# Transposing DMAs in place of TensorE transposes, and a normalisation on GpSimd

**Profiler page.** One profiled execution on the slowest core, in us unless ns is written; L12 is line 12 of the kernel. 1 busy time (PEld: TensorE's weight loads), 2 busy tenths in 40 slices (PEclk: granted clock), 3 DMA queues, 4 the chain that ended last, 5 costly groups with the idle time before them and its releaser, 6 DMA issues.

```text
span 744.4 us, 11004 instructions; the slowest of 8 cores (741.1 to 744.4 us)
## 1 busy us (share of the span) xinstructions
PE 631.8 (85%) x3711; PEld 341.7 (46%) x3767; DVE 291.2 (39%) x678; ACT 252.7 (34%) x445; POOL 141.9 (19%) x270
## 2 busy tenths in 40 slices
PE   0874375679789789889999999999999999999992
PEld 0853255345555655534444444444444444444441
DVE  4443776838787787300030020020021053433343
ACT  1031764766776765500030020020011043333333
POOL 1200004400000000057434424429521000000000
PEclk9997776989999999999999999999999999999997
DMA  7999636993543330359999779889999269999994
GB/s 195 193 149 173 246 114 163 215 189 115 201 168 114 129 128 2 143 80 165 150 210 164 101 157 144 110 150 160 154 172 270 65 171 319 304 312 303 301 316 164
DMA packets 59389, 131.72 MB, mean 177 GB/s; under 512 B 11747, under 2 KB 44964, under 8 KB 54180
## 3 DMA queue, kind: packets, MB, share of 16 engines
q0 software_dynamic: 42176, 42.48, 42.2%
q1 hardware_dynamic: 17158, 88.52, 35.2%
HBM read 129.26 MB, written 44.06 MB: 233 GB/s over the span
## 4 chain that ended last, share of the span: by engine, by line
PE 78%; DVE 11%; issue 6%; ACT 2%; another core or an unknown queue 1%; DMA 0%; SPq 0%; DVEq 0%; ACTq 0%
PE pffn L603 26%; PE pffn L629 22%; PE pff L540 7%; PE pconv L500 4%; PE pffn L610 4%; DVE n2fm L767 2%; PE ptr L519 2%; DVE ya L850 2%; PE pax L524 1%; PE psq L436 1%; PE pconv L505 1%; DVE bnst L748 1%; ACT ya L1007 1%; PE ptr L476 1%
## 5 line engine op out<-in xcount | busy, mean ns | idle before, releaser
L603 PE MATMUL pffn<-lbuf,n2fm 128*128 128x512 bf16 x878 | 193.1, 379 | 2.2 <-DVE fst L887 1.2
L399 POOL DMA_DIRECT2D lbuf<-wk x192 | 102.4, 616 | 402.9 <-PE pff L540 185.9
L603 PEld LDWEIGHTS pffn<-lbuf,n2fm 128*128 128x128 bf16 x896 | 87.6, 98 | 107.2 <-issue 1.7
L629 PE MATMUL pffn<-w,n2fm 128*128 128x512 bf16 x503 | 112.3, 379 | 0.4
L907 DVE TENSOR_SCALAR_CACHE_REDUCE fst<-pffn 128x512 f32<-128x512 f32 x32 | 22.1, 692 | 207.1 <-PE pffn L614 206.6
L1035 ACT ACTIVATE fjunk<-fst 128x512 bf16<-128x512 f32 x32 | 20.2, 630 | 206.4 <-DVE fst L907 206.3
L629 PEld LDWEIGHTS pffn<-w,n2fm 128*128 128x128 bf16 x512 | 50.0, 98 | 60.5
L540 PE MATMUL pff<-lbuf,n2fm 128*128 128x512 bf16 x253 | 56.1, 379 | 1.3 <-DVE fst L887 1.1
L629 PE MATMUL pffn<-lbuf,n2fm 128*128 128x512 bf16 x249 | 56.2, 379 | 0.4
L850 DVE SCALAR_TENSOR_TENSOR ya<-xb,ds,pconv 128x512 f32<-128x512 f32 x64 | 47.1, 736 | 19.7 <-PE pconv L500 13.1
L1051 ACT ACTIVATE fr<-fr,nbf,rsf 128x1024 f32<-128x1024 f32 x32 | 37.1, 1230 | 34.8 <-DMA fr<-f_scr 31.9
(11 more groups left out here) (190 smaller groups left out, 679.5 us busy)
## 6 DMA issues: line engine op xcount, KB each, us to landing
lbuf<-wk POOLq DMA_DIRECT2D x192, 128.0 KB, 11.5
xb<-u SPq DMA_DIRECT2D x8, 2048.0 KB, 10.2
x_scr<-xb SPq DMA_DIRECT2D x8, 2048.0 KB, 7.0
f_scr<-fst SPq DMA_DIRECT2D x40, 256.0 KB, 6.6
x1a<-x_scr SPq DMA_DIRECT2D x5, 2048.0 KB, 10.4
fr<-f_scr SPq DMA_DIRECT2D x8, 1280.0 KB, 10.9
y<-x1a SPq DMA_DIRECT2D x20, 512.0 KB, 6.4
w<-wk POOLq DMA_DIRECT2D x64, 128.0 KB, 10.7
```

The costliest lines, as they stand in the source:

```text
L399: g.dma_start(out=lbuf[:, 512 * f:512 * f + 512], in_=wk[P * f:P * f + P, col0:col0 + 512]).then_inc(d_w[f], 16)
L603: i = t.matmul(out=pffn[t2][:, :], lhsT=fmcol(f, t2), rhs=lbuf[:, 512 * f:512 * f + 512], start=(f == 0), stop=False)
L629: t.matmul(out=pffn[n % 8][:, :], lhsT=fmcol(f, t2), rhs=wsrc[:, 512 * f:512 * f + 512], start=(f == 0), stop=False)
```

**Old kernel.**

- time, median of 3 runs: 745.24 us
- profiled execution: time; span of its slowest core: 746.06 us; 744.4 us
- busy: TensorE, VectorE, ScalarE: 631.8, 291.2, 252.7 us
- 200 to 240 us (loop): TensorE, VectorE, ScalarE busy of 40 us: 34.64, 32.89, 27.77 us
- 200 to 240 us: granted TensorE clock, DMA share: 0.96, 0.44
- 360 to 745 us (behind the loop): TensorE busy of 385 us: 368.97 us

**Task.**

```python
x = x + _layernorm(_L0_attn_ref(_layernorm(x), ...))   # S4: causal convolution along the 4096 features, plus D * u
x = x + _layernorm(_L0_ffn_ref(_layernorm(x), ...))    # x @ kernel + bias + two LoRA terms

# _L0_attn_ref: K is the S4 kernel of length L = 4096, from the 64 states
y = irfft(rfft(u, n=2 * L) * rfft(K, n=2 * L), n=2 * L)[..., :L]
return y + D[0] * u

# _L0_ffn_ref: kernel is 4096 x 4096; LoRA rank 32, chosen by a gate per batch, and a shared one
base_out = x @ kernel + bias
return base_out + (x @ A_eff.T) @ B_eff.T + (x @ A_shared.T) @ B_shared.T
```

**Modification.**

- Both transposes of a tile become one DMA each, issued by SyncE from n1b or n2b straight into n2fm. The TensorE transposes, the VectorE copies and the two PSUM tiles for them go; the convolution has four PSUM tiles instead of three, and the carried state two of its own.
- The first normalisation of tiles 1 to 7 runs on GpSimd, among its weight loads. Tile 0 stays on ScalarE.
- The statistics of tile i+2 are taken in stage i, behind the convolution's evictions of tile i; before, those of tile i+1 were taken between them. The statistics of tile 0 start one step earlier in the prologue.
- The residual addition and the square behind it go by halves. The means are no longer formed in a step of their own (the scale is in the squares and the square root).
- The loads of the LoRA B matrices wait for the band's load.

```diff
@@ sync
+            def transpose1(t_i):
+                if t_i == 0:
+                    s.wait_ge(a_n1, 1)
+                else:
+                    s.wait_ge(g_n1, t_i)
+                s.dma_start(out=fmtile(t_i), in_=n1b[:, :], transpose=True).then_inc(d_tr1, 16)
+
+            def transpose2(t_i):
+                s.wait_ge(a_n2, t_i + 1)
+                s.wait_ge(t_conv, NCH * (t_i + 1))
+                s.dma_start(out=fmtile(t_i), in_=n2b[:, :], transpose=True).then_inc(d_tr2, 16)
+
+            transpose1(0)
             s.wait_ge(v_kz0, 1)
...
                     s.dma_start(out=xb[(i + 2) % 3][:, :], in_=u[P * (i + 2):P * (i + 3), :]).then_inc(d_u[(i + 2) % 3], 16)
+                if i + 1 < TT:
+                    if i == 3:
+                        s.wait_ge(t_lb, 8)
+                    transpose1(i + 1)
                 if i < TT:
-                    s.wait_ge(v_x1, i + 1)
+                    s.wait_ge(v_x1, 2 * (i + 1))
                     s.dma_start(out=x1_scr[P * i:P * i + P, :], in_=xb[i % 3][:, :]).then_inc(d_x1out[i % 3], 16)
...
+                if i < TT:
+                    transpose2(i)
@@ gpsimd
+            g.wait_ge(d_band, 16)
             for k in range(4):
                 g.dma_start(out=lbt[:, D * k:D * k + D], in_=lora_bt[P * k:P * k + P, :]).then_inc(d_lb, 16)
+            def norm1(t_i):
+                c1 = slice(t_i, t_i + 1)
+                g.wait_ge(v_l1, L1 * t_i + 4)
+                g.wait_ge(d_tr1, 16 * t_i)
+                g.tensor_scalar(out=n1b[:, :], in0=xb[t_i % 3][:, :], scalar1=rs1[:, c1], scalar2=nb1[:, c1],
+                                op0=OP.mult, op1=OP.add).then_inc(g_n1, 1)
+
+            norm1(1)
+            norm1(2)
...
+                if kg in (16, 32):
+                    norm1(2 + kg // 16)
+                if kg == 32:
+                    for t_i in range(5, TT):
+                        norm1(t_i)
@@ tensor
             def conv(t_i):
-                t.wait_ge(v_tr, group1(t_i, 3) + 1)
-                if t_i >= 2:
-                    t.wait_ge(a_ax, t_i - 1)
+                t.wait_ge(d_tr1, 16 * (t_i + 1))
...
-            def second_transposes(t_i):
...
+            def lora_a_product(t_i):
+                t.wait_ge(d_tr2, 16 * (t_i + 1))
                 if t_i >= 1:
                     t.wait_ge(a_ax, t_i)
...
-                if 1 <= i <= TT:
-                    second_transposes(i - 1)
-                if i + 1 < TT:
-                    first_transposes(i + 1)
+                if 1 <= i < TT:
+                    lora_a_product(i - 1)
+                if i == TT + 1:
+                    lora_a_product(TT - 1)
@@ vector
                     for gg in range(NCH):
                         idx = NCH * i + gg
                         v.wait_ge(t_conv, idx + 1)
...
-                        if i + 1 < TT:
-                            bn_piece(i + 1, gg)
                     if i + 1 < TT:
-                        ln1_aggregate(i + 1)
+                        ln1_finish(i + 1)
...
-                if i + 1 < TT:
-                    first_evacs(i + 1)
+                if i + 2 < TT:
+                    for gg in range(3, NCH):
+                        bn_piece(i + 2, gg)
+                    ln1_aggregate(i + 2)
@@ scalar
-                    if i + 1 < TT:
-                        norm1(i + 1)
```

More of the change, by code:

```diff
@@ L117, in build_nc @@
         ysq = [sb(f"ysq{i}", [P, 2 * NCH]) for i in range(2)]
-        smy, msy, nvy, sdy, rsy, nall = (sb("smy", [P, 2 * TT]), sb("msy", [P, 2 * TT]), sb("nvy", [P, TT]),
-                                         sb("sdy", [P, TT]), sb("rsy", [P, TT]), sb("nall", [P, TT]))
-        sm2, ms2, nv2, sd2, rs2, nb2 = (sb("sm2", [P, 2 * TT]), sb("ms2", [P, 2 * TT]), sb("nv2", [P, TT]),
+        smy, nvy, sdy, rsy, nall = (sb("smy", [P, 2 * TT]), sb("nvy", [P, TT]),
+                                    sb("sdy", [P, TT]), sb("rsy", [P, TT]), sb("nall", [P, TT]))
+        sh2, sm2, nv2, sd2, rs2, nb2 = (sb("sh2", [P, 4 * TT]), sb("sm2", [P, 2 * TT]), sb("nv2", [P, TT]),
                                         sb("sd2", [P, TT]), sb("rs2", [P, TT]), sb("nb2", [P, TT]))
         fsq = sb("fsq", [P, 2 * 8 * TT])
-        smf, msf, nvf, sdf, rsf, nbf = (sb("smf", [P, 2 * TT]), sb("msf", [P, 2 * TT]), sb("nvf", [P, TT]),
-                                        sb("sdf", [P, TT]), sb("rsf", [P, TT]), sb("nbf", [P, TT]))
+        smf, nvf, sdf, rsf, nbf = (sb("smf", [P, 2 * TT]), sb("nvf", [P, TT]),
+                                   sb("sdf", [P, TT]), sb("rsf", [P, TT]), sb("nbf", [P, TT]))
         tiles = ExitStack()
@@ L219, in build_nc @@
         t_la, v_lo, v_la, t_lb, a_lb = sem("t_la"), sem("v_lo"), sem("v_la"), sem("t_lb"), sem("a_lb")
-        v_bn, v_l1, a_sd1, a_n1 = sem("v_bn"), sem("v_l1"), sem("a_sd1"), sem("a_n1")
-        t_tr, v_tr = sem("t_tr"), sem("v_tr")
+        v_bn, v_l1, a_sd1, a_n1, g_n1 = sem("v_bn"), sem("v_l1"), sem("a_sd1"), sem("a_n1"), sem("g_n1")
+        d_tr1, d_tr2 = sem("d_tr1"), sem("d_tr2")
         t_s, a_s = sem("t_s"), sem("a_s")
@@ L231, in build_nc @@
         v_eps = sem("v_eps")
-        L1, LY, L2, LF = 4, 5, 4, 6
+        L1, LY, L2, LF = 4, 4, 4, 5
+        QS = float(D) ** 0.5
+        VS = -1.0 / (float(D) * D)
         pro_psum = ExitStack()
@@ L247, in build_nc @@
         c = loop_psum.enter_context
-        pconv = [c(nc.psum_tensor(f"pconv{i}", [P, 512], F32)) for i in range(3)]
-        pst = c(nc.psum_tensor("pst", [P, 512], F32))
+        pconv = [c(nc.psum_tensor(f"pconv{i}", [P, 512], F32)) for i in range(4)]
+        pst = [c(nc.psum_tensor(f"pst{i}", [P, 512], F32)) for i in range(2)]
         pax = c(nc.psum_tensor("pax", [P, 512], F32))
         pff = c(nc.psum_tensor("pff", [P, 512], F32))
-        ptr = [c(nc.psum_tensor(f"ptr{i}", [P, 1024], BF16)) for i in range(2)]
         loop_psum.close()
@@ L263, in build_nc, with fmtile @@
         block = e(nc.Block())
[L265 to L271, removed]
+        def fmtile(t_i):
+            return bass.AP(n2fm, D * t_i, [[TT * D, P], [P, FC], [1, P]])
         def fmcol(ch, t_i):
@@ L277, in sslot @@
         def sslot(sidx):
-            return (pst, pax)[sidx % 2][:, 0:P]
+            return pst[sidx % 2][:, 0:P]
         lora_bank = [pff, pax]
@@ L496, in conv @@
                         i.then_inc(t_s, 1)
-                    if idx >= 3:
-                        t.wait_ge(v_yev, idx - 2)
+                    if idx >= 4:
+                        t.wait_ge(v_yev, idx - 3)
                     for k in range(NLOC):
-                        i = t.matmul(out=pconv[idx % 3][:, P * k:CH], lhsT=fmcol(NLOC * cc + k, t_i),
+                        i = t.matmul(out=pconv[idx % 4][:, P * k:CH], lhsT=fmcol(NLOC * cc + k, t_i),
                                      rhs=tb[:, 0:CH - P * k], start=(k == 0), stop=(cc == 0 and k == NLOC - 1))
@@ L504, in conv @@
                             t.wait_ge(a_s, sidx)
-                        i = t.matmul(out=pconv[idx % 3][:, :], lhsT=sst[(sidx - 1) % 2][:, :], rhs=ob[:, :],
+                        i = t.matmul(out=pconv[idx % 4][:, :], lhsT=sst[(sidx - 1) % 2][:, :], rhs=ob[:, :],
                                      start=False, stop=True)
                     i.then_inc(t_conv, 1)
-            def second_transposes(t_i):
-                t.wait_ge(a_n2, t_i + 1)
+            def lora_a_product(t_i):
+                t.wait_ge(d_tr2, 16 * (t_i + 1))
                 if t_i >= 1:
                     t.wait_ge(a_ax, t_i)
[L513 to L527, removed]
+                for ch in range(FC):
                     i = t.matmul(out=pax[0:AK, 0:P], lhsT=astk[:, AK * ch:AK * ch + AK], rhs=fmcol(ch, t_i),
-                                 start=False, stop=(ch == FC - 1))
+                                 start=(ch == 0), stop=(ch == FC - 1))
                 i.then_inc(t_ax, 1)
@@ L545, in ffn_first @@
                          start=False, stop=True).then_inc(t_f0, 1)
-            t.wait_ge(d_cst, 16 * 5)
-            first_transposes(0)
+            t.wait_ge(d_cst, 16 * 4)
             t.wait_ge(d_band, 16)
@@ L600, in _ @@
                     for t2 in range(TT):
+                        if f == 0 and oc == 1 and t2 == TT - 1:
+                            t.wait_ge(v_f0, TT)
                         if f == 0 and oc > 1:
@@ L761, in ln1_finish, with ln_var, ln_bias @@
                 v.tensor_tensor(out=ds[:, c1], in0=rs1[:, c1], in1=dbc[:, :], op=OP.mult).then_inc(v_l1, 1)
[L763 to L783, removed]
+            def ln_var(sem_, n0, sm, nv, t_i):
+                c1, s1, s2 = slice(t_i, t_i + 1), slice(2 * t_i, 2 * t_i + 1), slice(2 * t_i + 1, 2 * t_i + 2)
+                v.scalar_tensor_tensor(out=nv[:, c1], in0=sm[:, s1], scalar=sm[:, s1], op0=OP.mult,
+                                       in1=sm[:, s2], op1=OP.subtract).then_inc(sem_, 1)
+            def ln_bias(sem_, n0, sm, sd, rs, nb, t_i):
                 c1 = slice(t_i, t_i + 1)
```

(122 more changed lines are left out.)

12 lines of the change are left out of this document (2 added, 10 removed).

**Predicted.** The prediction took waits between TensorE, VectorE and ScalarE to bound the loop, and a full TensorE behind it. Savings of about 5 us (five stages), 15 (LoRA stages) and 4 (ahead of the loop), together 24, gave 721 us, range 688 to 754.

**Outcome.** Slower: a run takes 1.5% more time than it did.

| | before | after |
|---|---|---|
| time, median | 745.10 us (4 runs) | 756.28 us (4 runs) |
| ratio, 95% interval | | 1.0151 [1.0113, 1.0188] |
| profiled execution: time; span of its slowest core | 746.06; 744.4 us | 751.97; 750.4 us |
| busy: TensorE, VectorE, ScalarE | 631.8, 291.2, 252.7 us | 600.0, 274.2, 227.4 us |
| 200 to 240 us (loop): TensorE, VectorE, ScalarE of 40 us | 34.64, 32.89, 27.77 us | 23.23, 31.27, 26.60 us |

In some executions the cores of one die run at a lower granted clock (0.86 to 0.88 beside 0.95 in a run of the kernel before that took 801.61 us), and the ratios leave out such slow runs, as they do the one of 840.06 us among the four before.

What follows compares the result with a forecast made beforehand.

Steps and rivals of the forecast that it cites:

- the term of 15 us for the two LoRA stages: Stages with LoRA products: products run while the transpose is under way, 28.4 us a stage instead of 35.9, saving 15 us.
- the way to the other side: Loop: transposes sharing their queue with 2 MB transfers take 14 us, GpSimd 11; seven 35 us stages, about 765 us; slower 0.22.
- Ahead of the loop: Before the first convolution: TensorE's 7.69 us wait for the band shrinks as LoRA loads start later, saving 4 us.
- The single durations: Estimates within a loop stage: GpSimd's normalisation of a tile 7.6 us, a 1 MB DMA transpose 9.5 us.
- The steady stage: Loop stage set by a new chain: 27.4 us, 1 us less than before, about 5 us over five stages.
- The four terms of the sum: Serial chain of a loop stage: evictions 9.5 us, finish 0.8, GpSimd normalisation 7.6, DMA transpose 9.5, together 27.4 us.

**Why the prediction was wrong.**

The forecast was 721 us, with a range of 688 to 754; the changed kernel took 756.28, and the kernel before 745.10.

**The main cause of the slowdown.** A transposing DMA takes several times as long while GpSimd's queue has loads in flight, and the first transposes of two tiles met such loads. Tile 1's landed 24.0 us after its issue and tile 3's 27.2, against 6.7 to 7.2 for the undisturbed ones, and TensorE stood still for 29.6 and 15.9 us. With the LoRA B loads and the first weight loads left out, the changed kernel took 737.55 us instead of 756.28 (ratios to the kernel before 0.9883 and 1.0151), and no first transpose took more than 10.6 us. The kernel before without the same loads took 739.52, a ratio of 0.9918. So the loads cost the old kernel 0.8% and the new one 2.7%; without them the two are nearly even (737.55 and 739.52 us). Of these two the changed kernel ends its loop 10.4 us earlier (314.5 and 324.9 us) and gives that back behind it, where the chain shows 13 us loads of each tile's feed-forward rows. Moving the loads only moved the price: issued early again they met tile 0's transpose, which then took 56.5 us to issue, and the kernel took 782 us or more, beside 746 to 750 for the kernel before; with half of the weight loads held back behind tile 3's transpose they met tile 2's second one, 19.7 us, and the kernel took 751.61 (ratio 1.0034).

**The step that failed** is the term of 15 us for the two LoRA stages: that the LoRA products would run while the transpose is under way, and that these stages would then be like the steady ones, 28.4 us each. The forecast priced the transpose at 9.5 us in every stage and put what GpSimd's loads, which run in these stages, do to it at nothing. From tile 1's convolution to tile 3's the changed kernel took 75.4 us, where 71.8 were there before and 56.8 were forecast, and the stage ahead of them, which meets the loads first, grew from 28.6 to 39.5. Without the loads they took 63.2 and 22.7 us (the kernel before without them 71.4 and 28.4): the overlap was there, but the two LoRA stages gained 8 us and not 15. The forecast named a slow transpose as the way to the other side, but in every stage and by 2 MB transfers on SyncE's queue. Those cost a transpose 1 to 5 us (9.7 us to issue right behind a 2 MB store, 4.8 elsewhere); the 24 and 27 us came in the main from GpSimd's loads, in two of seven stages.

**Ahead of the loop** 4 us were forecast because the LoRA B loads start behind the load of the band (the matrix of the convolution's local products). The band did land sooner, 6.6 us after its issue instead of 11.8. But its issue came 3.9 us later (58.31 for 54.42), and the first convolution began only 1.3 us earlier. The statistics of tile 0 are taken a step earlier, and VectorE now stood still for the square root in them, TensorE behind it:

```profile
44.05 0.16 DVE L756 RECIPROCAL rs<-sd 128x1 f32<-128x1 f32 x1 [2.19 <-ACT sd L964]
...
45.23 0.46 PE L464 MATMUL psq<-mp 128*128 128x128 f32 x2 [1.72 <-DVE mp L778]
...
48.18 0.77 PE L464 MATMUL psq<-mp 128*128 128x128 f32 x2
```

Behind that wait TensorE's granted clock was 0.50, from 48 to 60 us, and a pair of squarings took 0.77 us instead of 0.46; before, it was 1.00 until 52 us. That the wait brought the clock down is read from the order of events; no run took the wait away. The later start of the LoRA B loads is also what put them beside tile 1's transpose.

**The single durations** were allowed too much: GpSimd normalised a tile in 3.75 us, not 7.6, and an undisturbed transpose landed in 6.7 to 7.2 us, not 9.5. The Trainium skill, Advanced Engine Details and Errata, X-Bar Transpose (TRN2), has transposing DMAs as fast as regular ones. Here 1 MB within SBUF took 6.7 us at best and a plain 2 MB store to HBM had a median of 6.7, so the measurement says half that store's rate, and far less beside other loads; no plain 1 MB copy within SBUF was measured.

**The steady stage** came out at 27.8 us, close to the 27.4 of the sum by coincidence. The four terms of the sum (evictions, finish, normalisation, transpose) measured 10.6, 0.7, 3.75 and 7.9 us from tile 5's first eviction to tile 6's first product (237.56 to 260.48 us), 22.9 together, and the transpose no longer decided the stage. In that of tile 5 it had landed, and TensorE's first products had run from 232.0 us on, when TensorE waited 4.54 us for ScalarE's copy of the carried state, which ScalarE reaches only behind the second normalisation of the tile before. That chain runs through VectorE's variance step, a step of one element to a partition, and GpSimd's normalisation held it for 3.2 us (0.22 without it). With the normalisation on ScalarE and the loads still there the stage was 25.5 us. Without the loads, moving the normalisation to ScalarE took the kernel from 737.55 to 720.47 us, 2.6% below the kernel before without loads (739.52). The Trainium skill, SBUF — State Buffer, Who interferes with whom, states that a VectorE instruction with two inputs in SBUF contends with a GpSimd instruction that reads SBUF. The trace agrees, since the one-input reduction that ran 0.3 us earlier, beside the same normalisation, took 0.17 us.

So the gain was there, and two neighbours took it: GpSimd's loads about 14 us (2.7 less 0.8 points of 745), and GpSimd's normalisation about 17 us, the latter measured without the loads. With the loads in place and the normalisation on ScalarE the kernel took 742.86 and 747.00 us, two runs and too few for an interval. That the kernel without loads and with the normalisation on ScalarE, at 720.47 us, comes out at the 721 forecast is luck: its steady stage is 25.0 us and not 27.4, and it takes 10 us longer behind the loop than either kernel with loads.

**What stays open.** Why the loads slow a transpose so much: the hardware queue moved 83,062 packets after the change and 17,158 before, with 16.75 MB more, which is about 4,100 packets of 256 bytes for each 1 MB transpose; that such small packets lose against the loads' larger ones is a guess that no run isolated. How the delay of tile 3's transpose divides between the weight loads and the 2 MB load just ahead of it is open too: without half of the weight loads beside it the issue still took 11.7 us instead of 5. So is why the loads of feed-forward rows behind the loop are slower once the changed loop ends early.

**What to carry to other kernels.**

Price a transposing DMA by what else is in flight when it runs, not by its bytes, and look at the stages with weight loads first: here they were where it was slow. Moving work to GpSimd was not free for VectorE even though GpSimd was idle; look for a small VectorE instruction with two inputs on the critical chain beside it. When busy time falls on three engines and the end does not move, list the start of each stage on both traces: here two of eight stages held the whole loss (10.9 and 10.4 us).

**What the runs showed of the hardware.**

- A transposing DMA of 1 MB from SBUF to SBUF held SyncE's queue for 4.8 us when undisturbed, and up to 56.5 us beside GpSimd's loads; a plain 2 MB store was issued in 0.3 to 0.5 us. Right behind such a store on its own queue the transpose took 9.7 us to issue.
- A VectorE instruction of one element to a partition with two SBUF inputs took 3.22 us beside GpSimd's normalisation and 0.22 without; a reduction with one input beside it took 0.17.
- GpSimd normalised 128x4096 elements from f32 to bf16 in 3.75 us, as fast as ScalarE (3.80).
- Where TensorE had stood still for a transpose, from 82 to 106 us, its granted clock was 0.50, the lower of its two levels (1.2 GHz), and the first groups of four local products behind it took 1.07 us instead of the 0.54 of later ones.
